# Layer norm, K and V projection: statistics of the next block issued ahead of the matmuls of this one, and the V copies on ScalarE

### What does this kernel compute?

```
xn = _layernorm(x, axis=-1)                        # x: (2, 8192, 1024) f32
q, k, v = xn @ Wq, xn @ Wk, xn @ Wv                # 1024 x 1024 each
scores = where(causal, -inf, q @ k.T)
s = softmax(scores / sqrt(1024)) @ v
g = silu( (silu(xn @ wg.T) * (xn @ wu.T)) @ wd.T ) # hidden 3072, weights int / 127
return x + s * g
```

### Which lines change?

The function that handled one block at a time is split into load, statistics, normalize-with-transpose, and K/V. One loop goes over the 16 key blocks and the 4 query blocks. Within a pass of it the load of the block after next and the statistics of the next block are emitted between the transposes and the K/V matmuls of the current block. The V copies out of PSUM are emitted on ScalarE in place of VectorE. The store of K is emitted ahead of the V copies in place of behind them.

```
-        def xn_phase(src_h, ntile, kv, base):
...
-                        E.qwait("v", "t", kv_tmark[-1])
-                        E.qwait("v", "vst")
-                        v_evac.append(E.qsop("v", lambda v, sti=sti,
-                                             vtgt=vtgt: v.tensor_copy(
-                            vst[:, sti, :], vtgt)))
...
-        xn_phase(xk_h, 64, True, 0)
-        if nphase >= 3:
-            xn_phase(xq_h, 16, False, 64)
+        entries = [(xk_h, b, True) for b in range(16)]
+        if nq_tiles:
+            entries += [(xq_h, b, False) for b in range(4)]
+        NB = len(entries)
...
+        def emit_load(gb):
+            src_h, lb, kv = entries[gb]
+            bpar = gb % 2
+            if gb >= 2:
+                E.qwait("sy", "v", nmark[-1])
...
+        def emit_stats(gb):
+            bpar = gb % 2
+            g4 = 4 * gb
+            E.qwait("v", "xkb4_%d" % bpar, ld_ms[gb])
...
+            rstd_ms[gb] = E.mark("v")
+
+        def emit_norms(gb):
...
+                if len(tr_tm) >= 2:
+                    E.qwait("v", "t", tr_tm[-2])
+                v_m = E.qsop("v", dep=rstd_ms[gb], fn=lambda v,
...
+        def emit_kv(gb):
...
+            E.qwait("pl", "a")
+            E.qdma("pl", "kst", lambda g, lb=lb: g.dma_start(
+                out=kT_s[lb],
+                in_=kst.ap().rearrange("p c q -> p (c q)")))
...
+                if len(v_evac) >= 2:
+                    E.qwait("t", "a", v_evac[-2])
...
+                E.qwait("a", "t", kv_tmark[-1])
+                E.qwait("a", "vst")
+                v_evac.append(E.qsop("a", lambda a, sti=sti,
+                                     vtgt=vtgt: a.activation(
+                    out=vst[:, sti, :], in_=vtgt, func=AF.Copy)))
...
+        emit_load(0)
+        emit_stats(0)
+        emit_load(1)
+        for gb in range(NB):
+            emit_norms(gb)
+            if gb + 2 < NB:
+                emit_load(gb + 2)
+            if gb + 1 < NB:
+                emit_stats(gb + 1)
+            emit_kv(gb)
```

More of the change, by code:

```diff
@@ L284, in build @@
         nmark = []
-        def xn_phase(src_h, ntile, kv, base):
[L287 to L381, removed]
-                if kv:
[L384 to L419, removed]
-                        kv_tmark.append(E.qgroup("t", fns, "t"))
-                        E.qwait("v", "t", kv_tmark[-1])
-                        E.qwait("v", "vst")
-                        v_evac.append(E.qsop("v", lambda v, sti=sti,
-                                             vtgt=vtgt: v.tensor_copy(
-                            vst[:, sti, :], vtgt)))
-                    E.qwait("pl", "a")
-                    E.qdma("pl", "kst", lambda g, b=b: g.dma_start(
-                        out=kT_s[b],
-                        in_=kst.ap().rearrange("p c q -> p (c q)")))
-                    E.qwait("pl", "v")
-                    E.qdma("pl", "vst", lambda g, b=b: g.dma_start(
-                        out=vv_s[b],
-                        in_=vst.ap().rearrange("p t e -> p (t e)")))
@@ L437, in build @@
-        xn_phase(xk_h, 64, True, 0)
-        if nphase >= 3:
-            xn_phase(xq_h, 16, False, 64)
+        entries = [(xk_h, b, True) for b in range(16)]
+        if nq_tiles:
+            entries += [(xq_h, b, False) for b in range(4)]
+        NB = len(entries)
+        tr_evac = []
+        tr_tm = []
+        k_evac = []
+        v_evac = []
+        kv_tmark = []
+        rstd_ms = {}
+        ld_ms = {}
+        def emit_load(gb):
[3 more added lines that the diff above has]
+                E.qwait("sy", "v", nmark[-1])
+            E.qdma("sy", "xkb4_%d" % bpar,
+                   lambda s, lb=lb, bpar=bpar, src_h=src_h: s.dma_start(
+                       out=xkb4[:, bpar, :, :],
+                       in_=src_h[lb * 512:(lb + 1) * 512, :].rearrange(
+                           "(ti p) d -> p ti d", p=128)))
+            ld_ms[gb] = E.mark("xkb4_%d" % bpar)
@@ new lines, in emit_stats @@
+        def emit_stats(gb):
+            bpar = gb % 2
+            g4 = 4 * gb
+            E.qwait("v", "xkb4_%d" % bpar, ld_ms[gb])
+            for ti in range(4):
+                b2 = ti % 2
+                E.qsop("v", lambda v, bpar=bpar, ti=ti, b2=b2: v.bn_stats(
+                    bn6[:, b2, 0:6], xkb4[:, bpar, ti, 0:512]),
+                    dep=(aggr_m[-2] if len(aggr_m) >= 2 else 0))
+                E.qsop("v", lambda v, bpar=bpar, ti=ti, b2=b2: v.bn_stats(
+                    bn6[:, b2, 6:12], xkb4[:, bpar, ti, 512:1024]),
+                    dep=-10**9)
+                aggr_m.append(E.qsop("v", lambda v, g4=g4, ti=ti, b2=b2:
+                                     v.bn_aggr(
+                    mvall[:, g4 + ti, :], bn6[:, b2, :])))
+            E.qsop("v", lambda v, g4=g4: v.tensor_scalar_add(
+                veps[:, g4:g4 + 4], mvall[:, g4:g4 + 4, 1:2], EPS))
+            E.qsop("v", lambda v, g4=g4: v.tensor_scalar(
+                out=rstdall[:, g4:g4 + 4], in0=veps[:, g4:g4 + 4],
+                scalar1=0.5, scalar2=0.5, op0=ALU.mult, op1=ALU.add))
+            E.qsop("v", lambda v, g4=g4: v.reciprocal(
+                rstdall[:, g4:g4 + 4], rstdall[:, g4:g4 + 4]))
+            for _ in range(5):
+                E.qsop("v", lambda v, g4=g4: v.tensor_mul(
+                    fsb[:, 0, 0:4], rstdall[:, g4:g4 + 4],
+                    rstdall[:, g4:g4 + 4]))
+                E.qsop("v", lambda v, g4=g4: v.tensor_mul(
+                    fsb[:, 0, 0:4], fsb[:, 0, 0:4], veps[:, g4:g4 + 4]))
+                E.qsop("v", lambda v: v.tensor_scalar(
+                    out=fsb[:, 0, 0:4], in0=fsb[:, 0, 0:4],
+                    scalar1=-0.5, scalar2=1.5, op0=ALU.mult, op1=ALU.add))
+                E.qsop("v", lambda v, g4=g4: v.tensor_mul(
+                    rstdall[:, g4:g4 + 4], rstdall[:, g4:g4 + 4],
+                    fsb[:, 0, 0:4]))
+            rstd_ms[gb] = E.mark("v")
@@ new lines, in emit_norms @@
+        def emit_norms(gb):
+            src_h, lb, kv = entries[gb]
+            bpar = gb % 2
+            pb = gb % 2
+            g4 = 4 * gb
+            for ti in range(4):
+                tile = 4 * lb + ti
+                par = ti % 2
+                if len(tr_tm) >= 2:
+                    E.qwait("v", "t", tr_tm[-2])
+                v_m = E.qsop("v", dep=rstd_ms[gb], fn=lambda v,
+                             bpar=bpar, ti=ti, par=par,
+                             g4=g4: v.tensor_scalar(
+                    out=xnr[:, par, :], in0=xkb4[:, bpar, ti, :],
+                    scalar1=mvall[:, g4 + ti, 0:1],
+                    scalar2=rstdall[:, g4 + ti:g4 + ti + 1],
+                    op0=ALU.subtract, op1=ALU.mult))
+                if ti == 3:
+                    nmark.append(v_m)
+                E.qwait("t", "v", v_m)
+                if len(tr_evac) >= 2:
+                    E.qwait("t", "a", tr_evac[-2])
+                tr_tm.append(E.qgroup("t", [
+                    (lambda t, dcc=dcc, par=par: t.transpose(
+                        trA[:, par * 1024 + dcc * 128:
+                            par * 1024 + (dcc + 1) * 128],
+                        xnr[:, par, dcc * 128:(dcc + 1) * 128],
+                        ident[:]))
+                    for dcc in range(DC)], "t"))
+                E.qwait("a", "t")
+                if kv:
+                    fn = (lambda a, pb=pb, ti=ti, par=par: a.activation(
+                        out=xns[:, pb, :, ti * 128:(ti + 1) * 128],
+                        in_=trA[:, par * 1024:(par + 1) * 1024]
+                        .rearrange("p (c q) -> p c q", q=128),
+                        func=AF.Copy))
+                else:
+                    fn = (lambda a, tile=tile, par=par: a.activation(
+                        out=xnq[:, :, tile * 128:(tile + 1) * 128],
+                        in_=trA[:, par * 1024:(par + 1) * 1024]
+                        .rearrange("p (c q) -> p c q", q=128),
+                        func=AF.Copy))
+                tr_evac.append(E.qsop("a", fn))
@@ new lines, in emit_kv @@
+        def emit_kv(gb):
+            src_h, lb, kv = entries[gb]
+            if not kv:
+                return
+            pb = gb % 2
+            a_xns = E.mark("a")
+            for e in range(DC):
+                ph = e % 2
+                E.qwait("t", "a", a_xns)
+                if len(k_evac) >= 2:
+                    E.qwait("t", "a", k_evac[-2])
+                kv_tmark.append(E.qgroup("t", [
+                    (lambda t, dcc=dcc, pb=pb, e=e, ph=ph: t.matmul(
+                        psBC[:, ph * 512:(ph + 1) * 512],
+                        wk_b[:, dcc, e * 128:(e + 1) * 128],
+                        xns[:, pb, dcc, :],
+                        start=(dcc == 0), stop=(dcc == DC - 1)))
+                    for dcc in range(DC)], "t"))
+                E.qwait("a", "t", kv_tmark[-1])
+                E.qwait("a", "kst")
+                k_evac.append(E.qsop("a", lambda a, e=e, ph=ph:
```

(36 more changed lines are left out.)

### What does the profiler show before the change?

How to read it: one execution, slowest core, us unless ns; L and a number is a source line. 1 busy time by engine, 2 the same in 40 slices (tenths; PEclk the granted TensorE clock), 3 DMA queues, 4 the chain that set the end, 5 groups by cost and what they waited for, 6 DMA issues and landing times.

```text
span 2459.0 us, 24604 instructions; the slowest of 8 cores (2441.8 to 2459.0 us)
## 1 busy us (share of the span) xinstructions
PE 1715.3 (70%) x8544; PEld 821.7 (33%) x8544; DVE 614.6 (25%) x1420; ACT 488.9 (20%) x778; POOL 80.7 (3%) x149
## 2 busy tenths in 40 slices
PE   0333667756775677529699899998577867878875
PEld 0222333323332333224244344443233333434332
DVE  1000232343234323460011001100334224141330
ACT  0333222112211221123011011100222222131221
POOL 0000000000000000000000000000000000000000
PEclk9855778887888788859799999999799989998998
DMA  9996221222122222220533003300877768485843
GB/s 192 205 211 150 101 102 70 86 86 103 70 86 86 101 71 86 86 69 8 148 77 77 18 18 77 78 18 17 274 240 258 241 204 281 179 272 207 266 153 146
DMA packets 165752, 320.67 MB, mean 130 GB/s; under 512 B 105088, under 2 KB 111232, under 8 KB 143104
## 3 DMA queue, kind: packets, MB, share of 16 engines
q0 software_dynamic: 29968, 151.00, 20.7%
q1 hardware_dynamic: 124144, 149.20, 20.1%
q10 hardware_dynamic: 11520, 18.88, 2.1%
HBM read 283.41 MB, written 60.82 MB: 140 GB/s over the span
## 4 chain that ended last, share of the span: by engine, by line
PE 58%; DMA 16%; DVE 10%; issue 6%; ACT 5%; another core or an unknown queue 3%; ACTq 1%; DVEq 1%; SPq 1%; POOL 0%; POOLq 0%
PE psBC L391 10%; DMA vbuf<-vv_s 7%; PE psD L551 7%; PE psA L509 7%; PE psA L414 5%; PE psD L414 4%; PE psA L626 4%; PE psD L759 3%; PE psD L519 3%; PE psBC L519 3%; PE psBC L759 3%; DMA kbuf<-kT_s 2%; PE psBC L452 2%; DVE bn L311 2%
## 5 line engine op out<-in xcount | busy, mean ns | idle before, releaser
L360 PE MATMUL psA<-ident_b,xnr 128*128 128x128 bf16 x640 | 73.4, 302 | 288.8 <-DVE xnr L348 275.6
L391 PE MATMUL psBC<-xns,wk_b 128*128 128x512 bf16 x1024 | 235.8, 393 | 24.1 <-ACT xns L369 24.1
L250 PE MATMUL psA<-ident_b,wst 128*128 128x128 bf16 x576 | 69.3, 294 | 189.0 <-DMA wst<-wg 86.7
L509 PE MATMUL psA<-xnq,wgu 128*128 128x512 bf16 x768 | 175.6, 382 | 28.8 <-DMA wgu<-wuT_s 28.8
L551 PE MATMUL psD<-wdT_b,hact 128*128 128x512 bf16 x768 | 168.3, 379 | 21.3 <-ACT g_b L560 17.7
L759 PE MATMUL psBC<-vbuf,pT 128*128 128x512 bf16 x512 | 135.3, 412 | 67.9 <-DMA vbuf<-vv_s 61.1
L360 PEld LDWEIGHTS psA<-ident_b,xnr 128*128 128x128 bf16 x640 | 62.3, 138 | 304.5 <-issue 302.0
L626 PE MATMUL psA<-kbuf,qT 128*128 128x512 bf16 x608 | 144.3, 396 | 23.9 <-DMA kbuf<-kT_s 20.4
L391 PEld LDWEIGHTS psBC<-xns,wk_b 128*128 128x128 bf16 x1024 | 101.8, 100 | 153.6 <-issue 43.4
L369 ACT ACTIVATE xns<-psA 128x1024 bf16<-128x1024 bf16 x64 | 62.0, 1021 | 444.1 <-PE psA L360 444.1
L759 PE MATMUL psD<-vbuf,pT 128*128 128x512 bf16 x576 | 144.3, 396 | 6.8 <-DMA vbuf<-vv_s 6.8
(11 more groups left out here) (83 smaller groups left out, 1692.6 us busy)
## 6 DMA issues: line engine op xcount, KB each, us to landing
vbuf<-vv_s POOLq DMA_DIRECT2D x72, 1024.0 KB, 5.7
kbuf<-kT_s SPq DMA_DIRECT2D x40, 1024.0 KB, 9.9
xkb<-xk SPq DMA_DIRECT2D x16, 2048.0 KB, 8.8
kbufX<-kT_s SPq DMA_DIRECT2D x32, 1024.0 KB, 13.4
kT_s<-kst POOLq DMA_DIRECT2D x16, 1024.0 KB, 4.1
vv_s<-vst POOLq DMA_DIRECT2D x16, 1024.0 KB, 4.2
wgu<-wgT_s SPq DMA_DIRECT2D x48, 256.0 KB, 3.2
wgu<-wuT_s SPq DMA_DIRECT2D x48, 256.0 KB, 4.6
```

The costliest lines, as they stand in the source:

```text
L250: wfree=wfree, hpar=hpar: t.transpose(trA[:, par * 1024 + (rb - r0) * 128: par * 1024 + (rb - r0 + 1) * 128], wstf[:, hpar * 12288 + rb * ...
L360: (lambda t, dcc=dcc, par=par: t.transpose(trA[:, par * 1024 + dcc * 128: par * 1024 + (dcc + 1) * 128], xnr[:, par, dcc * 128:(dcc + 1) * ...
L391: (lambda t, dcc=dcc, pb=pb, e=e, ph=ph: t.matmul(psBC[:, ph * 512:(ph + 1) * 512], wk_b[:, dcc, e * 128:(e + 1) * 128], xns[:, pb, dcc, : ...
L509: gb=gb: t.matmul(psA[:, gb + sh * 512:gb + (sh + 1) * 512], wgu[:, par, 0, dcc, :], xnq[:, dcc, qs + sh * 512:qs + (sh + 1) * 512], start ...
```

### How fast was the old version?

| what | value |
|---|---|
| time, median of 3 runs | 2460.91 us (2455.7 to 2463.0) |
| the profiled execution's own time | 2460.53 us |
| its span on the slowest core | 2459.0 us |
| TensorE matmul busy | 1715.3 us (70%) |
| VectorE busy | 614.6 us (25%) |
| ScalarE busy | 488.9 us (20%) |
| mean granted TensorE clock | 0.871 |
| first and last transpose of the stage (L360) | 262.9 and 1101.1 us |
| first and last K matmul (L391) | 268.3 and 1019.3 us |

### Did it help?

Faster: a run takes 9.8% less time than it did.

The changed kernel takes 2220.91 us (median of 10 runs, 2213.96 to 2229.5) against 2461.87 us before; the ratio is 0.9018, 95% interval 0.8996 to 0.9039, or 241 us less. The forecast was 2202 us with a range of 2184 to 2230.

A forecast was written before the change was run, and what follows sets the result against it. TensorE sets the time in the key-block loop, held up by VectorE once per block. From 2461 us, 239 us of wait and 20 us of clock were subtracted, giving 2202 us, range 2184 to 2230.

The forecast's parts named there:

- The wait removed: Key-block loop: fifteen key blocks lose their wait for VectorE, 224.3 us, first query wait about 14.8 us, together 239 us.
- The transposes: Between V and K: left at 5.6 us, only the last V copy standing ahead of the first transpose copy.
- The clock: Start of K: full clock may save 2.0 us a block, 30 us over fifteen; two thirds counted, 20 us.
- The strongest way to end slower: K and V: denser TensorE work throttled to half clock throughout, losing about 180 us, 2640 us in all; slower 0.01.
- The later stages: Stages behind a barrier after the block loop: should not move.

### Why was the prediction nearly right?

**The main cause.** VectorE runs its instructions in the order in which they were emitted, and the statistics of the next block stood behind the V copies of this one, which wait for the last V matmul. TensorE therefore stood still for 14.8 to 15.2 us ahead of each key block but the first. The change takes this away: the wait at the transposes fell from 275.6 to 57.5 us, the block period from 49.16 to 34.13 us. Fifteen periods make 225 us; together with the first query block, the stretch from the first to the last transpose shrank from 838.2 us (262.9 to 1101.1) to 599.2 us (265.8 to 865.0), 239 us, on the slowest core of either profile. That is nearly all of the 241 us measured.

**The wait removed: right.** The prediction added 224.3 us for fifteen key blocks and 14.8 us for the first query block, 239 us, and left the other three query waits in place. The stage gave back 239 us, and the three waits of about 12 us are still there. The 20 us of waiting that the key blocks keep, 1.3 us each for the third tile, lie beside ScalarE's copies and cost next to nothing: when extra matmuls in the pauses cut this wait to 0.5 us a block, transposes and copies still took 5.3 us.

**Which part of the change does it.** The prediction named both parts, the statistics moved ahead and VectorE freed of the V copies, and did not separate them. They are two ways of undoing the same order on VectorE. The V copies on ScalarE alone, in the old order of emission, gave 2219.94 us, the whole gain. The new order alone, with the V copies on VectorE, gave 2273.11 us: the statistics hide, but one V copy and one normalize, 2.45 us of wait, stand ahead of the first transpose of each block. Once the V copies are on ScalarE, the rewritten loop is worth nothing that can be measured.

**The transposes: nearly right.** They were left at 5.6 us a block, on the ground that only the last V copy stands ahead of the first transpose copy. They took 5.3 us on a core whose trace is complete. The two ready tiles are now transposed in 1.06 us where it took 1.87 us before, but this shortens little, because ScalarE sets the length: the last V copy (1.02 us) and the four transpose copies (3.81 us) follow each other without a pause.

**The clock: the step that failed.** The prediction read a half-clock start of K from one block, took 2.0 us for each of fifteen blocks, and counted two thirds of it, 20 us, as gained. K gained nothing; it got some 7 us longer. K's matmuls over the stage, on the slowest core before, with the V copies moved alone, and with the changed kernel's pauses filled (busy us, mean ns, idle before):

```profile
L391 PE MATMUL psBC<-xns,wk_b 128*128 128x512 bf16 x1024 | 235.8, 393 | 24.1 <-ACT xns L369 24.1
...
L392 PE MATMUL psBC<-xns,wk_b 128*128 128x512 bf16 x1024 | 243.3, 402 | 21.8 <-ACT xns L370 21.8
...
L412 PE MATMUL psBC<-xns,wk_b 128*128 128x512 bf16 x1024 | 223.6, 379 | 4.8 <-ACT xns L379 4.8
```

In the changed kernel itself the mean is 401 ns. The idle time taken away was 224.3 us in fifteen blocks and the periods gave 225 us, so the shorter transposes and the longer K about cancel, and the 20 us counted on the clock are the 19 us between 2202 and 2221.

There were two errors. The block that was read began K at half clock, and not every block did: before, six of sixteen on that core began K slowly (a first-copy pause of 3.97 us against 2.29), so that at 2.0 us each only about 12 us could be had, not 30. The row of the next block's transposes in the same trace has a mean clock of 0.65, not 0.50, a sign that the clock could be back before K; that block began K at 1.00. And the transposes leave TensorE sparse, with 2.1 to 2.3 us of work in some 5.3 us and pauses of 0.3 to 1.4 us, after which the granted clock is 0.50 at the start of K in ten of the sixteen blocks, four more than before.

With ten extra matmuls per block filling those pauses, every block began K fast, the period was 32.92 us on all cores and the kernel took 2203.46 us. So the slow starts cost the changed kernel some 17 us. That this is close to the 19 us missing from the forecast is luck in part, since only 12 us of slow starts (235.8 less 223.6) were there before. The extra matmuls shorten the pauses and also add matmuls of another shape than the transposes; no run separates the two.

The Trainium skill, "TensorE: Matmul & The Clock Gate", section "A second HAM failure mode: psum-queue depth-cycling", says of a kernel that cycles through PSUM banks that frequent, very short idle times between groups of matmuls make the clock swing between its two levels. The traces agree: 10 of 16 blocks began K slowly with pauses of at most 1.4 us, and none did once these were filled.

**The strongest way to end slower did not come.** The forecast named a half clock throughout K and V, at 2640 us. Behind the start of K, the K and V matmuls kept a granted clock of 0.98 to 1.00 in the windows read. The later stages did not move: from the last transpose to the end one core took 1346 us before (1101.7 to 2448.1) and 1347 us after (863.8 to 2210.7).

### What carries over to other kernels?

Where one engine's wait repeats with the same length in every pass, look on the releasing engine for the instruction just ahead of the late work: if that one waits for the end of the pass, move it to another engine or move the late work ahead of it, since here either took away at least 12 of 14.8 us. Look at the order within each engine's stream: here, rewriting the program's order across engines brought nothing beyond what moving the copies had done to VectorE's stream. Read a repeated cost, such as a half-clock start, over all passes before multiplying the one that happens to be in view.

### What did the runs show of the hardware?

In ten of sixteen blocks of the changed kernel the granted clock was 0.50 at the start of K, behind transposes with pauses of 0.3 to 1.4 us; in the other six, behind the same instructions, it was 1.00. The blocks that begin K at 0.50 come in one order that repeats every eight blocks, five of each eight, on all eight cores; no run shows why. Extra matmuls whose result is thrown away made the kernel 17 us shorter.

With the new order alone and V copied by VectorE, four of the eight cores, two on each die, were granted 0.81 in the execution profiled, neither of the two levels, for most of four blocks, and the other four were not; a V group of sixteen matmuls then started every 4.20 us in place of 3.45. No run here shows what brings this level about.
